# Two graph and expert layers on one core: low coefficient pieces as 64-column products, additions on VectorE, expert rows fetched by gathers

## The diff under test

The changes, in the order of the time they act in:

- Graph groups: the low pieces (64 columns) are multiplied by a second product into the columns of the middle pieces, so that the sums are 144 columns wide. The kept copies and GpSimd's additions go; VectorE adds the sums to the matrices straight from PSUM, in two additions a group. ScalarE writes the coefficients widened by 16 (`expanded`), so that the weighting has no broadcast coefficient operand. The window masks are made for five groups at once. The two layer norms woven in are cut into steps of their own.
- Both expert parts: no scatter and no zeroed table. The normalised rows are stored in node order (`xn_rows`); `place` computes by one-hot products which node stands in each of an expert part's rows, and GpSimd gathers each block's 128 rows just ahead of it. The expert biases are added after the blocks.
- Layer 0: the W2 of block 2 and later is read on GpSimd's queue instead of SyncE's; the block's transposes stand before the previous block's result; the column counts, ranks and ends of the edge list move behind the blocks.
- Running maxima: one-hot and gathered stretches alternate, four flag buffers instead of three, and each stretch is stored two stretches later.
- Layer 1: the weight ring has five places instead of three, of which places 2 to 4 are loaded when the graph part's operands are free.

```diff
             def window_sums(s, u, first):
                 for t in range(NT):
                     at = s * 1536 + t * TCOL
-                    m = pe.matmul(psflat[:, at:at + KC * WIN], ohs[:, s, u, t * TP:t * TP + 128],
-                                  weighted[:, s, u].rearrange("p k n -> p (k n)"),
-                                  start=first and t % 2 == 0, stop=False, skip_group_check=True)
+                    pieces = weighted[:, s, u].rearrange("p k n -> p (k n)")
+                    pe.matmul(psflat[:, at:at + K2 * WIN], ohs[:, s, u, t * TP:t * TP + 128], pieces[:, 0:K2 * WIN],
+                              start=first and t % 2 == 0, stop=False, skip_group_check=True)
+                    m = pe.matmul(psflat[:, at + K1 * WIN:at + K2 * WIN], ohs[:, s, u, t * TP:t * TP + 128],
+                                  pieces[:, K2 * WIN:KC * WIN], start=False, stop=False, skip_group_check=True)
...
-                        pe.wait_ge(sums_out2, g - 1)
+                        pe.wait_ge(flushed, g - 1)
...
-            def keep_sums(g):
-                act.wait_ge(e_used, g + 1)
...
+            def expand(g):
+                act.wait_ge(coef_out, min(g * GC // (2 * CU) + 1, 6))
+                if g >= 3:
+                    act.wait_ge(e_oh, g - 2)
+                nc.scalar.copy(expanded[:, g % 3], coef[:, g * GC:(g + 1) * GC, :].unsqueeze(3).to_broadcast(
+                    [EP, GC, KC, WIN])).then_inc(coef_wide, 1)
...
             def narrow_groups():
                 for g in range(EG + 2):
...
+                    f, s = g - 2, g % 2
+                    if f >= 0:
...
+                        flushes.mark(tt(adj5[:, 0:5, :, win], adj5[:, 0:5, :, win], rows_of(sums, 0, 5), ALU.add))
                     if g < EG:
...
+                        if g % OW == 0:
+                            n = min(OW, EG - g) * GC
...
+                        one_hot(s, 0, srcf[:, g * GC:g * GC + 1])
+                    if g < EG:
+                        one_hot(s, 1, srcf[:, g * GC + 1:g * GC + 2])
+                    flushes.wait()
+                    if f >= 0:
+                        tt(adj5[:, 0:4, :, win], adj5[:, 0:4, :, win], rows_of(sums, K1, K2), ALU.add
+                           ).then_inc(flushed, 1)
+                    if g < EG:
+                        one_hot(s, 2, srcf[:, g * GC + 2:g * GC + 3])
+                    if g < EG:
+                        dve.wait_ge(coef_wide, g + 1)
+                        tt(weighted[:, s], ohw[:, g // OW % 2, g % OW * GC:(g % OW + 1) * GC].unsqueeze(2).to_broadcast(
+                            [EP, GC, KC, WIN]), expanded[0:EP, g % 3], ALU.mult).then_inc(e_oh, 1)
...
-            def add_sums(g):
...
-                pool.tensor_tensor(adj5[:, 0:5, :, win], adj5[:, 0:5, :, win], rows_of(g, 0, 5), ALU.add
...
-            def dispatch(n):
...
-                pool.wait_ge(put_ready, n + 1)
-                for k in range(2):
-                    for t in range(NT):
-                        pool.indirect_dma_start(xs.ap(), bass.IndirectOffsetOnAxis(ap=put[:, k, t:t + 1], axis=0),
-                                                xn[:, t, :], None).then_inc(xs_put, 16)
+            def gather_rows(dst, n, col, sem_):
+                pool.indirect_dma_start(dst, None, xn_rows[n].ap(),
+                                        bass.IndirectOffsetOnAxis(ap=spots[:, col:col + 1], axis=0)
+                                        ).then_inc(sem_, 16)
...
+            def second_weights(b):
+                if b >= 2:
+                    e = pool.value_load(blkexp[0:1, b:b + 1], min_val=0, max_val=E0 - 1)
+                    pool.wait_ge(b_y, b - 1)
+                    pool.dma_start(fw2[:, b % 2], f2v[bass.ds(e, 1)].rearrange("o p c h -> p (o c) h")
+                                   ).then_inc(fw2_more[b % 2], 16)
+
+            def feed_blocks(b0, b1):
+                for b in range(b0, b1 + 1):
+                    if b < b1:
+                        if b >= 2:
+                            pool.wait_ge(b_xT, b - 1)
+                        gather_rows(fx[:, b % 2, :], 0, b, fx_loaded[b % 2])
+                    if b > b0:
+                        second_weights(b - 1)
...
-            for s in range(3, E1 // 2):
-                pool.wait_ge(s_y, s - 2)
-                pool.dma_start(ew[:, s % 3, 1], w2v[s]).then_inc(ew2_more[s % 3], 16)
+            pool.wait_ge(xn_stored, 32)
+            pool.wait_ge(spots_out, 2)
+            for s in range(E1 // 2):
+                if s >= 4:
+                    pool.wait_ge(s_xT, s - 3)
+                gather_rows(xe[s % 4], 1, s, xe_loaded[s % 4])
+                if s < RING:
+                    continue
+                pool.wait_ge(s_y, s - RING + 1)
+                pool.dma_start(ew[s % RING][1], w2v[s]).then_inc(ew2_more[s % RING], 16)
...
+            def place(nb, count):
+
+                pe.wait_ge(spot_ready, count)
+                for i in range(2 * NT):
+                    m = pe.matmul(ps[:, 7, 0:nb], spot_row[:, i, :], spot_col[:, i, 0:nb], start=(i == 0),
+                                  stop=(i == 2 * NT - 1))
+                m.then_inc(spot_mm, 1)
...
             def block_step(s, c):
                 block_hidden(s, c)
+                if not is_last(s):
+                    turn_block(ahead(s), c + 1)
                 if c not in (0, NFULL):
                     block_result(back(s), c - 1)
-                if not is_last(s):
-                    turn_block(ahead(s), c + 1)
...
-            pe.wait_ge(adj_ready, 5)
-            for t in range(NT):
-                for s in range(NT):
-                    m = pe.matmul(ps[0:TP, 6, t:t + 1], adjT[:, s, t * TP:(t + 1) * TP], ones[0:TP, 0:1],
-                                  start=(s == 0), stop=(s == NT - 1))
-            m.then_inc(p_mm, 1)
...
+            pe.wait_ge(b_y_out, NFULL)
+            rest_of_blocks(pe, rest)
+            expert_bias(E0, b2e0)
+            pe.wait_ge(adj_ready, 5)
+            for t in range(NT):
+                for s in range(NT):
+                    m = pe.matmul(ps[0:TP, 0, t:t + 1], adjT[:, s, t * TP:(t + 1) * TP], ones[0:TP, 0:1],
+                                  start=(s == 0), stop=(s == NT - 1))
+            m.then_inc(p_mm, 1)
...
-                if b // 2 in PE_DB:
-                    i = PE_DB.index(b // 2)
+                i, h = b // 4, b // 2 % 2
+                if b % 2 == 0:
...
+                for b in range(NMB):
+                    if b % 4 == 0 and b // 4 + 2 < NSET:
+                        sp.wait_ge(onehot_ready, b // 4 + 1)
+                        load_sources(b // 4 + 2)
+                    if b + 4 < NMB:
+                        sp.wait_ge(run_step, b + 1)
+                        load_flags(b + 4)
+                    if b >= 2:
+                        store_runs(b - 2)
...
             sp.wait_ge(c_out, 14)
-            sp.dma_start(ew[:, 2, 0], w1v[2]).then_inc(ew1_loaded[2], 16)
-            sp.dma_start(ew[:, 2, 1], w2v[2]).then_inc(ew2_loaded[2], 16)
-            for s in range(3, E1 // 2):
-                sp.wait_ge(s_h, s - 2)
-                sp.dma_start(ew[:, s % 3, 0], w1v[s]).then_inc(ew1_loaded[s % 3], 16)
+            for s in range(2, RING):
+                sp.dma_start(ew[s][0], w1v[s]).then_inc(ew1_loaded[s], 16)
+                sp.dma_start(ew[s][1], w2v[s]).then_inc(ew2_loaded[s], 16)
+            sp.wait_ge(norm_ready, 6)
+            sp.dma_start(node_major(xn_rows[1].ap()), xn[:, :, :]).then_inc(xn_stored, 16)
+            for s in range(RING, E1 // 2):
+                sp.wait_ge(s_h, s - RING + 1)
+                sp.dma_start(ew[s % RING][0], w1v[s]).then_inc(ew1_loaded[s % RING], 16)
```

More of the change, by code:

```diff
@@ L43 @@
 WIN = 16
+OW = 5
 NW = -(-N // WIN)
@@ L55 @@
 NMB = -(-E // MB)
-NDB = -(-NMB // 2)
-PE_DB = [d for d in range(NDB) if d % 2 == 0]
+NSET = -(-NMB // 4)
+NGOT = NMB // 4
 EPS = 1e-5
@@ L283, in gps_kernel @@
         ye = flat[:, 3328:3328 + 3 * D].rearrange("p (s d) -> p s d", s=3)
-        ew = shared[:, :].rearrange("p (s w e n) -> p s w e n", s=3, w=2, e=2)
+        EW_AT = ((0, 2048), (4096, 6144), (8192, 10240), (12288, 14336), (16384, 19584))
+        ew = [[arena[:, at:at + 2048].rearrange("p (e n) -> p e n", e=2) for at in pair] for pair in EW_AT]
+        RING = len(EW_AT)
         lst = sb("lst", [128, KD, 6])
@@ L297, in gps_kernel @@
         btab = nc.dram_tensor("btab", [N, DB], F32, kind="Internal")
-        xs = nc.dram_tensor("xs", [SPARE + 2 * N, D], F32, kind="Internal")
+        xn_rows = [nc.dram_tensor(f"xn_rows{i}", [N, D], F32, kind="Internal") for i in range(2)]
         fys = nc.dram_tensor("fys", [NBLK * 128, D], F32, kind="Internal")
@@ L352, in gps_kernel @@
         fw2_loaded = [sem("fw2_loaded0"), sem("fw2_loaded1")]
+        fw2_more = [sem("fw2_more0"), sem("fw2_more1")]
         fy_stored = [sem("fy_stored0"), sem("fy_stored1")]
[L354 to L358, removed]
```

(88 more changed lines are left out.)

280 lines of the change are left out of this document (119 added, 161 removed).

## What the kernel has to compute

```python
xn = _layernorm(x)
# layer 0: relational graph convolution + linear attention with a 1024-wide feed-forward
x = x + _L0_gnn_ref(xn, src, dst, edge_type_8, basis, comp, loop_weight, bias) + _L0_mix_ref(xn[None], ...)[0]
# layer 0 experts: 8 experts, 256 -> 1024 -> 256, top 2 of each node
x = x + _L0_ffn_ref(_layernorm(x)[None], ...)[0]
xn = _layernorm(x)
# layer 1: sum, normalised sum and maximum of neighbours' rows (128 columns of bases) + lambda mixing
x = x + _L1_gnn_ref(xn, edge_weight1, ..., edge_index, batch0) + _L1_mix_ref(xn[None], ...)[0]
# layer 1 experts: 64 experts, 256 -> 512 -> 256, top 2 of each node
x = x + _L1_ffn_ref(_layernorm(x)[None], ...)[0]

# the relational part: W_r = sum_b comp[r, b] * basis[b]; messages are summed by dst
W = einsum('rb,bio->rio', comp, basis)
H = einsum('ni,rio->nro', x, W)
agg = segment_sum(H[src, etypes], dst, num_segments=N_NODES)
# an expert part
h = act(xe @ W1[e] + b1[e]); y = h @ W2[e] + b2[e]; out = sum over the node's top 2 of gate * y
```

## Where the time went without the edit

| What | before |
|---|---|
| time, median of 3 | 1082.61 us (1081.18 to 1084.16) |
| profiled execution: its time, its span | 1087.43 us, 1085.7 us |
| busy share PE, PEld, DVE, ACT, POOL | 67%, 49%, 46%, 17%, 31% |
| chain that ended last | PE 42%, DVE 24%, DMA 17%, issue 4%, POOL 3% |
| router and ranking of layer 0, 352 to 403 us | PE 33.15, DVE 20.70, POOL 12.00 us busy; granted clock 0.50 |
| 14 blocks of layer 0, 403 to 530 us | PE 108.10, DVE 15.42, ACT 34.59 us busy; clock 0.98; DMA 227 GB/s |
| results fetched, column counts, 530 to 602 us | PE 25.04, DVE 24.34, POOL 24.85 us busy |
| running maxima, 602 to 782 us | PE 136.78, DVE 105.32, POOL 73.05 us busy; clock 0.85 |
| router and ranking of layer 1, 842 to 870 us | PE 9.13, DVE 11.56, POOL 12.07 us busy |
| last fetch, 1056 to 1085 us | DVE 4.19, POOL 12.34 us busy |

### Profiler output for the unedited kernel

The page is one execution under the profiler, slowest core; times in us unless marked ns, Lnnn a source line. Parts: engine busy times, 40 slices in busy tenths (PEclk is TensorE's granted clock), DMA queues, the critical chain, the costliest instruction groups (busy, mean ns, idle before and its releaser), DMA issues.

```text
span 1085.7 us, 11873 instructions
## 1 busy us (share of the span) xinstructions
PE 731.7 (67%) x4099; PEld 529.6 (49%) x4099; DVE 504.2 (46%) x1062; ACT 181.0 (17%) x355; POOL 336.3 (31%) x340
## 2 busy tenths in 40 slices
PE   2467663989987488888318788777332388888770
PEld 2344553868776487777306455433222244444430
DVE  7449999376752611111233356488366422222211
ACT  1112212224221003222100021111100011111110
POOL 3236655577651120000313525363200411111113
PEclk9989876989999559999757989888655589999995
DMA  3420500000000246777641345464220179999952
GB/s 115 109 83 8 191 1 1 1 1 1 2 1 2 72 140 213 261 266 261 176 123 31 84 117 135 119 162 129 82 78 1 48 276 414 411 413 412 413 217 72
DMA packets 102288, 153.16 MB, mean 141 GB/s; under 512 B 12826, under 2 KB 78128, under 8 KB 102221
## 3 DMA queue, kind: packets, MB, share of 16 engines
q1 hardware_dynamic: 67814, 94.18, 26.0%
q0 software_dynamic: 15968, 41.15, 10.8%
q10 hardware_dynamic: 18438, 16.97, 4.7%
HBM read 127.45 MB, written 24.78 MB: 140 GB/s over the span
## 4 chain that ended last, share of the span: by engine, by line
PE 42%; DVE 24%; DMA 17%; issue 4%; POOL 3%; ACT 1%; DVEq 1%; SPq 0%; ACTq 0%; POOLq 0%
DMA big<-xs 10%; PE ps L1223 6%; PE ps L1088 4%; DVE big L1884 4%; PE ps L903 4%; DVE big L1612 4%; PE ps L1099 4%; PE ps L948 3%; DVE ya L1612 3%; PE ps L1335 3%; DMA arena<-in_L_ffn_W_dram 2%; PE ps L790 2%; PE ps L1358 2%; DVE arena L2298 2%; PE ps L889 2%
## 5 line engine op out<-in xcount | busy, mean ns | idle before, releaser
L948 PE MATMUL ps<-big 125*128 125x208 bf16 x825 | 97.6, 280 | 39.4 <-DVE big L1612 30.5
L948 PEld LDWEIGHTS ps<-big 125*128 125x128 bf16 x825 | 83.7, 109 | 57.2 <-DVE big L1612 36.1
L1223 PE MATMUL ps<-arena,early 125*128 125x512 bf16 (+1 forms) x315 | 79.8, 414 | 20.5 <-DVE arena L2298 15.2
L1884 DVE TENSOR_SCALAR big<-iota,srcf 125x640 bf16<-125x640 f16 x165 | 78.8, 533 | 2.0
L2298 DVE TENSOR_TENSOR_SCAN arena<-arena,ps 128x512 f32<-128x512 bf16 (+1 forms) x41 | 51.6, 1258 | 57.6 <-PE ps L1240 29.4
L1612 DVE TENSOR_TENSOR big<-ps,b1cols 128x512 f32<-128x512 f32 x32 | 22.1, 691 | 119.7 <-PE ps L1344 119.7
L722 POOL DMA_DIRECT2D arena<-in_L_ffn_W_dram x29 | 20.5, 706 | 155.0 <-PE ps L1358 155.0
L1088 PE MATMUL ps<-big,arena 128*128 128x128 f32 x448 | 55.9, 285 | 17.9 <-DVE big L2061 11.4
L647 POOL TENSOR_TENSOR arena<-arena,picks 125x400 f32 x28 | 37.2, 1330 | 89.2 <-ACT picks L1439 87.4
L1335 PE MATMUL ps<-arena,big 128*64 128x512 f32 x256 | 64.5, 626 | 0.2 <-DVE big L2385 0.2
L706 POOL DMA_INDIRECT lwo<-btab,srcs x40 | 39.5, 988 | 80.6 <-issue 50.5
(11 more groups left out here) (345 smaller groups left out, 1345.0 us busy)
## 6 DMA issues: line engine op xcount, KB each, us to landing
arena<-in_L_ffn_W_dram SPq DMA_DIRECT2D x63, 1024.0 KB, 9.1
arena<-in_L_ffn_W_dram POOLq DMA_DIRECT2D x29, 1024.0 KB, 11.1
rtab<-arena SPq DMA_DIRECT2D x40, 256.0 KB, 3.0
big<-xs ACTq DMA_DIRECT2D x46, 128.0 KB, 10.8
arena<-new_node SPq DMA_DIRECT2D x40, 128.0 KB, 4.2
xs<-zerob ACTq DMA_DIRECT2D x4, 1024.0 KB, 8.5
ys<-big ACTq DMA_DIRECT2D x32, 128.0 KB, 9.7
arena<-src_list SPq DMA_DIRECT2D x10, 250.0 KB
```

Of the source, the lines that this page charges most:

```text
L948: m = pe.matmul(psflat[:, at:at + KC * WIN], ohs[:, s, u, t * TP:t * TP + 128], weighted[:, s, u].rearrange("p k n -> p (k n)"), start=fir ...
L1223: m = pe.matmul(ps[:, 6 + b % 2, 0:n], split[:, t, k, :], onehot[:, i % 2, t, (b % 2) * MB:(b % 2) * MB + n], start=(k == 0 and t == 0), s ...
L1884: return v.tensor_scalar(ohs[:, s, u, :], iota16[0:EP, :], col, None, ALU.is_equal)
```

## Forecast, written ahead of the run

Bounds: VectorE in the early groups, TensorE in the late ones, DMA bytes in the last layer. Terms of -5 (groups), -14, -8, -12 and -20 sum to -59 us, about 1024 us, 8 in 10 between 1000 and 1050.

## On the chip

Faster: a run takes 7.0% less time than it did.

The changed kernel takes 1007.28 us (1006.22 to 1008.6) against 1083.15 us before on the same chip. The ratio is 0.9302, interval 0.9283 to 0.9322, so it gains 75.9 us. Each begins and ends at an instruction that both traces have.

A forecast was written before the change was run, and what follows sets the result against it.

The forecast's parts named there:

- W2's own queue: Blocks of the first expert layer: W2 on its own queue removes part of the stalls of about 9 us, -8 us.
- the early half: First 24 graph groups, VectorE the bound: 0.4 us saved a group, about 10 us in all.
- the late half: Last 31 graph groups, TensorE the bound: about 20 us lost to added products, of which idle time takes up perhaps 15.
- the cost of the added 64-column products: Late graph groups, 15 to 30 products a group: 0.04 to 0.05 us for each added one, about 20 us lost.
- GpSimd's additions as a burden on the one-hots: Early graph groups: three one-hots cost VectorE 1.64 us while GpSimd adds, 0.98 when it is idle.
- the column counts off the path: Ahead of the first expert layer's blocks: counts move under the fetch of results; with scatter gone and placing added, -14 us.
- the late flags: Running maxima: flags no longer queued behind stores; together with alternating products and gathered rows, about 12 us saved.
- the alternation of one-hot and gathered stretches: Running maxima, TensorE busy only 137 of 180 us: alternating, together with the flags, saves about 12 us.
- The ranking: Ahead of the last layer: its rows arrive near 860 instead of 870 us, part of the -20 us there.
- the ring of five weight buffers: Last layer, DMA 94% busy: two pairs of weights (4.2 MB, 10 us) move ahead of the stage, part of -20 us.
- The way named to the other side: Whole kernel: added products at 0.1 us in all 55 groups (+80 us) and starved last layer, about 1095 us; slower 0.03.
- Gathers queued behind W2: Last layer, in the way to the slower side: gathers queued behind W2 loads starve it and eat the remaining gains.

## Afterwards

### Why the prediction was right in sign and range, and wrong in parts

The forecast was 59 us faster, 1024 us, between 1000 and 1050; measured were 75.9 us and 1007.28 us. The sign and the range held. That the range held is partly luck: in the traces the groups gained 11.8 us more than forecast and the blocks 10.7 us more, both for reasons that the forecast had wrong in part, and the last layer 7.4 us less.

The measured 76 us have no single cause; they come from five stretches. Three things weigh most, and each was put back by itself. GpSimd's additions beside VectorE, put back on a tile that nothing depends on, cost 28 us (1035.46 us); the change moved the additions to VectorE, and the groups gained 16.8 us net. The old order of work within a block of layer 0 cost 19.6 us (1026.87 us); with the queue for W2, whose share overlaps with it, the new order makes the largest net gain of a stretch, 18.7 us. The column counts ahead of the blocks cost 13.6 us (1020.89 us).

- **Blocks of layer 0, 18.7 us in the traces, forecast 8.** The forecast gave the gain to W2's own queue, as the removal of stalls of about 9 us. That was a misreading: the chain of work showed 8.9 us of DMA, but it ran along the transfer while TensorE worked on the block before. The blocks came every 8.8 us on average, and TensorE stood still for weights in only 3 of 14, for 4.4 us in all. What held them was the order, in which VectorE kept the previous result before it kept the next block's rows; TensorE waited 1.15 us for them in a typical block (11.4 us in 9 waits of the whole stretch). In the changed kernel two such waits are left, and the blocks come every 7.3 us. With the old order alone put back the kernel took 1026.87 us, 19.6 us more. The queue matters once the order is right: with W2 alone put back on SyncE's queue it took 1019.14 us, 11.9 us more, as W1, issued behind the wait for W2's buffer, then lands just when TensorE needs it or later. By the traces the queue without the new order is worth 1.9 us.

- **Groups, 16.8 us, forecast 5.** The forecast had 10 us gained in the early half, where VectorE is the bound, and 5 us lost in the late half, where TensorE is. The early half was right: one-hots 555 to 379 ns, masks and weighting cheaper, two additions of 571 and 480 ns, a few tenths of a us less for VectorE per group; the first of the woven norms, which parts the halves, begins 8.2 us sooner. The late half gained 8.6 us. The step that failed there is the cost of the added 64-column products, put at 0.04 to 0.05 us each, which no run shows, and at 20 us in all. A pair of products starts every 0.092 us and one product of 208 columns every 0.089, so an added one costs 3 ns. Joined to one product of 208 columns again, the kernel took 1011.21 us, and its groups 0.8 us less. The forecast also saw GpSimd's additions as a burden on the one-hots of the early half only. Put back on a spare tile that nothing depends on, they cost 28 us (1035.46 us); the traces put 17.7 us of it in the early half and 8.9 in the late one, which then takes 172.9 us, as before the change (172.6). So the late half's gain has the size of what those additions cost there, and TensorE is idle in it 17.9 us instead of 25.8. The early half kept 8.2 of those 17.7 us; the likely reason is the two new additions on VectorE, 1.05 us a group, whose cost no run has measured. The forecast didn't count the cutting of the norms into steps: with them whole the kernel took 1011.66 us, of which the traces put 1.8 us in the groups, no more than the groups vary between runs.

- **Ranking of layer 0, 14.2 us, forecast 14.** The forecast moved the column counts off the path and took the scatter away. With the column counts, ranks and ends alone put back ahead of the blocks, and the gathers kept, the kernel took 1020.89 us, 13.6 us more, and the first hidden product came at 381.68 instead of 371.96 us. In the traces they hold 9.2 us of this stretch, so that part is right and for the reason given. The other 5.0 us are left to the scatter that became gathers, which no run has put back.

- **Running maxima, 13.8 us, forecast 12.** The size was right. Of the two reasons given, the late flags (loads of the flags that stand behind stores) bring 3 to 7 us (1014.29 us with them put back). That the alternation of one-hot and gathered stretches brings the rest is argued and not shown.

- **Last layer, 12.6 us with its ranking, forecast 20.** The ranking gave 8.5 of the 10 us. The step that failed is the ring of five weight buffers, put at 10 us for the two pairs of weights that it loads ahead: 4.3 MB fewer move during the steps (64.68 against 69.00 MB), which is 10.5 us at 411 GB/s, but the steps are only 4.1 us shorter. By the rates in the traces about 4 us went into a longer tail behind the last weights (11.0 us against 7.3) and, as an estimate, 2 us into a slower start. The gathers stand behind 1 MB of W2 in one queue and land after 17.4 us, so weights pile up and are worked off when the transfers are over. With W2 on another queue the gathers land after 5.7 us, the steps take 173.8 us, 8.2 less than before the change, and TensorE waits for weights instead of rows, 22.5 us for 21.1: DMA at 410 GB/s still bounds the stretch, and the late rows cost some 4 us of what the ring should have brought.

The way named to the other side had two parts. Added products at 0.1 us each were the same wrong term at double size. Gathers queued behind W2 did come about, at some 4 us instead of the last layer's whole gain. Nor do its terms give the 1095 us named: 80 us on top of the early half's 10 and the 14, 8 and 12 us of the other gains, with the last layer's 20 lost, is about 1119 us.

### What to carry to other kernels

A bf16 product of 208 columns split into 144 and 64 with the same total cost TensorE 3 ns, so low pieces can be folded into other sums in PSUM to save additions. Off the critical path, GpSimd's SBUF arithmetic still costs the one-hots and the two-operand work of VectorE; try the kernel with such work on a spare tile to see the price. A DMA in the chain of work is a stall only if the engine behind it stood still: look at the cadence of the steps and at who waits, and expect that an order and a queue that both bind at nearly the same time pay mostly together: here 1.9 and 7.9 us alone, 18.7 us both.

### What the runs showed of the hardware

- A pair of bf16 products of 144 and 64 columns, each with its own weight load of 128 columns, starts every 0.092 us at granted clock 1.0, and one product of 208 columns every 0.089 us; 15 products of 512 columns take 3.24 us in the kernel before, 0.216 us each. The Trainium skill, "TensorE: Matmul & The Clock Gate", section "Back-to-back issue gap", gives N/2.4 + 2.5 ns for an isolated product, 91.7 ns for the pair as an estimate from that page, and the trace agrees. The same section's sustained figures, 81 ns at 128 columns and 131 ns at 512, don't agree with 0.092 us for two products and 0.216 us for one; here the measurement decides.
- Beside GpSimd additions in SBUF, VectorE's one-hots took 562 instead of 379 ns and its two-operand bf16 product 611 instead of 474 ns, while its additions with one operand in PSUM kept 571 and 477 to 480 ns. A single one-hot took 373 to 978 ns beside them and 372 to 382 ns without. The Trainium skill, "SBUF — State Buffer", section "SBUF: two separate sides", says that VectorE and GpSimd share one pair of ports, needed by VectorE only in its two-port modes or with two SBUF inputs; the trace fits in all three kinds of operation, for the one-hots if they ran in a two-port mode, which no row names.
- The weighting went from 1054 to 474 ns. Where it began while GpSimd was idle, at 256.24 us, it took 0.80 us before. So as an estimate from these three numbers some 0.25 of the 0.58 us lie with GpSimd and the rest with the widened coefficients, if the two add up.
